# Key product on GpSimd, and three small duties moved from VectorE to ScalarE and GpSimd, in a recurrence and expert kernel

## The diff under test

The second exponential of a key tile, exp(k + u - c), becomes the first one, exp(k - c), times exp(u), a tensor_scalar on GpSimd; the denominator's scan writes a buffer of its own instead of running in place, as the product reads its input. The row statistics of the last four tiles are formed by ScalarE with two passes each, a mean and a sum of squared differences. ScalarE copies the initial values of the scans. The squares for the second normalization take the row sum in place of the mean, and the negative mean is formed by GpSimd.

```diff
--- before.py
+++ after.py
@@ -110,7 +110,6 @@
         half = sb("half", [P, CT], F32)
         shift = sb("shift", [P, CT], F32)
         minus_c = sb("minus_c", [P, CT], F32)
-        u_minus_c = sb("u_minus_c", [P, CT], F32)
         ebonus = sb("ebonus", [P, CT], F32)
         mask = sb("mask", [P, RB * SEG], F32)
         decay = sb("decay", [P, CT, RB * SEG], F32)
@@ -131,6 +130,8 @@
         bn = sb("bn", [P, GB, 6], F32)
         mv = sb("mv", [P, TILES, 2], F32)
         lnv = sb("lnv", [P, TILES], F32)
+        nmean = sb("nmean", [P, GB], F32)
+        dsq = sb("dsq", [P, GB], F32)
         rstd = sb("rstd", [P, TILES], F32)
         nmr = sb("nmr", [P, TILES], F32)
         sm = sb("sm", [P, TILES], F32)
@@ -182,6 +183,7 @@
         vn = arena_v[:, :].rearrange("p (n c) -> p n c", c=C)
         ek = arena_t[:, 0:TU].rearrange("p (k n) -> p k n", k=CT)
         s1, eav, sv = [arena_t[:, TU + i * TP:TU + (i + 1) * TP].rearrange("p (k n) -> p k n", k=CT) for i in range(3)]
+        sums = stage1[:, :, :].rearrange("p k f -> p (k f)")[:, 0:3 * RB * SEG].rearrange("p (a n) -> p a n", a=3)
         x2n = arena_s[:, 0:2 * C].rearrange("p (a c) -> p a c", a=2)
         junk = arena_s[:, 2 * C:3 * C]
 
@@ -248,6 +250,8 @@
 
         bn_done = sem("bn_done")
         mv_ready = sem("mv_ready")
+        mean_done = sem("mean_done")
+        dsq_done = sem("dsq_done")
         lnv_done = sem("lnv_done")
         rstd_ready = sem("rstd_ready")
         nmr_ready = sem("nmr_ready")
@@ -257,6 +261,7 @@
         k1_ready = sem("k1_ready")
         keys_ready = sem("keys_ready")
         v_used = sem("v_used")
+        v0_ready = sem("v0_ready")
         sv_ready = sem("sv_ready")
         s1_ready = sem("s1_ready")
         num_done = sem("num_done")
@@ -502,12 +507,21 @@
             def padded(buf, j):
                 return buf[:, j, :].rearrange("p (b n) -> p b n", n=SEG)
 
+            def bonus_keys(u):
+
+                j = u % CT
+                pool.wait_ge(k1_ready, u + 1)
+                if u == 0:
+                    pool.wait_ge(c_bonus, 5)
+                nc.gpsimd.tensor_scalar(rows_of(ek, j), padded(s1, j)[:, :, 1:SEG], ebonus[:, j:j + 1], None,
+                                        ALU.mult).then_inc(keys_ready, 1)
+
             def denominator(u):
 
                 j = u % CT
                 pool.wait_ge(keys_ready, u + 1)
                 pool.wait_ge(s1_ready, u + 1)
-                nc.gpsimd.tensor_tensor(rows_of(ek, j), rows_of(ek, j), padded(s1, j)[:, :, 0:T],
+                nc.gpsimd.tensor_tensor(rows_of(ek, j), rows_of(ek, j), padded(sums, u % 3)[:, :, 0:T],
                                         ALU.add).then_inc(den_done, 1)
 
             def ratio(u):
@@ -520,6 +534,9 @@
                                         ALU.mult).then_inc(y_done, 1)
 
             def second_norm(t):
+                pool.wait_ge(x1_ready, t + 1)
+                nc.gpsimd.tensor_scalar(nm[:, t:t + 1], sm[:, t:t + 1], -1.0 / C, None, ALU.mult).then_inc(nm_ready, 1)
+                pool.wait_ge(nm_ready, t + 1)
                 pool.wait_ge(rs2_ready, t + 1)
                 wait(pool, x2T_ready, t - 1)
                 nc.gpsimd.tensor_scalar(x2n[:, t % 2, :], xa[:, t, :], nm[:, t:t + 1], rs2[:, t:t + 1],
@@ -560,6 +577,8 @@
                 nc.gpsimd.tensor_tensor(out, plus, minus, op).then_inc(xf_ready, 1)
 
             for s in range(STEPS):
+                if at(s, LAG_STATES) is not None:
+                    bonus_keys(at(s, LAG_STATES))
                 if at(s, LAG_RATIO) is not None:
                     ratio(at(s, LAG_RATIO))
                 if at(s, LAG_NORM) is not None:
@@ -603,11 +622,28 @@
             act.dma_start(b1rows[:, :], b1.rearrange("e (k p) -> (e k) p", p=P)).then_inc(d_gate, 16)
             act.wait_ge(c_pool, 6 + E)
 
+            def statistics(j):
+
+                t = (NG - 1) * GB + j
+                if j == 0:
+                    act.wait_ge(d_x[NG - 2], 16)
+                wait(act, dsq_done, j)
+                nc.scalar.activation(junk, xa[:, t, :], ACT.Identity, scale=-1.0 / C,
+                                     accum_out=nmean[:, j:j + 1]).then_inc(mean_done, 1)
+                act.wait_ge(mean_done, j + 1)
+                nc.scalar.activation(junk, xa[:, t, :], ACT.Square, bias=nmean[:, j:j + 1],
+                                     accum_out=dsq[:, j:j + 1]).then_inc(dsq_done, 1)
+
             def first_rstd(g):
 
-                act.wait_ge(mv_ready, g * GB + GB)
-                nc.scalar.activation(lnv[:, g * GB:(g + 1) * GB], mv[:, g * GB:(g + 1) * GB, 1],
-                                     ACT.Ln, bias=eps[:, 0:1]).then_inc(lnv_done, 1)
+                if g < NG - 1:
+                    act.wait_ge(mv_ready, g * GB + GB)
+                    nc.scalar.activation(lnv[:, g * GB:(g + 1) * GB], mv[:, g * GB:(g + 1) * GB, 1],
+                                         ACT.Ln, bias=eps[:, 0:1]).then_inc(lnv_done, 1)
+                else:
+                    act.wait_ge(dsq_done, GB)
+                    nc.scalar.activation(lnv[:, g * GB:(g + 1) * GB], dsq[:, :],
+                                         ACT.Ln, bias=eps[:, 0:1], scale=1.0 / C).then_inc(lnv_done, 1)
                 act.wait_ge(lnv_done, g + 1)
                 nc.scalar.activation(rstd[:, g * GB:(g + 1) * GB], lnv[:, g * GB:(g + 1) * GB],
                                      ACT.Exp, scale=-0.5).then_inc(rstd_ready, 1)
@@ -626,16 +662,24 @@
                 nc.scalar.activation(s1[:, j, :].rearrange("p (b n) -> p b n", n=SEG)[:, :, 1:SEG],
                                      psK[j % 2].rearrange("p (b n) -> p b n", n=T), ACT.Exp,
                                      bias=minus_c[:, j:j + 1]).then_inc(k1_ready, 1)
-                nc.scalar.activation(ek[:, j, :], psK[j % 2], ACT.Exp, bias=u_minus_c[:, j:j + 1]).then_inc(keys_ready, 1)
+
+            def starting_state(u):
+
+                j = u % CT
+                act.wait_ge(vT_ready, u + 1)
+                wait(act, num_done, u - CT + 1)
+                nc.scalar.activation(sv[:, j, :].rearrange("p (b n) -> p b n", n=SEG)[:, :, 0],
+                                     psV[j % 2].rearrange("p (b n) -> p b n", n=T)[:, :, 0],
+                                     ACT.Copy).then_inc(v0_ready, 1)
 
             def variance_and_inverse(t, u):
 
 
                 if t is not None:
-                    act.wait_ge(nm_ready, t + 1)
+                    act.wait_ge(x1_ready, t + 1)
                     wait(act, sq_done, t)
-                    nc.scalar.activation(junk, xa[:, t, :], ACT.Square,
-                                         bias=nm[:, t:t + 1], accum_out=ssq[:, t:t + 1]).then_inc(sq_done, 1)
+                    nc.scalar.activation(junk, xa[:, t, :], ACT.Square, scale=-float(C),
+                                         bias=sm[:, t:t + 1], accum_out=ssq[:, t:t + 1]).then_inc(sq_done, 1)
                 if t is not None and t > TILES - 6:
                     high(t - (LAG_HIGH - LAG_RESIDUAL))
                 if u is not None:
@@ -645,7 +689,7 @@
                 if t is not None:
                     act.wait_ge(sq_done, t + 1)
                     nc.scalar.activation(lnv2[:, t:t + 1], ssq[:, t:t + 1], ACT.Ln,
-                                         bias=eps[:, 0:1], scale=1.0 / C).then_inc(lnv2_done, 1)
+                                         bias=eps[:, 0:1], scale=1.0 / C ** 3).then_inc(lnv2_done, 1)
                 if u is not None:
                     act.wait_ge(lnd_done, u + 1)
                     nc.scalar.activation(den, den, ACT.Exp, scale=-1.0).then_inc(r_ready, 1)
@@ -681,7 +725,7 @@
                                  ACT.Copy).then_inc(c_g3, 1)
             nc.scalar.activation(b1T[:, :, :].rearrange("p e f -> p (e f)"), psM[:, 128:256],
                                  ACT.Copy).then_inc(c_ready, 1)
-            act.wait_ge(c_bonus, 5)
+            act.wait_ge(c_bonus, 4)
             nc.scalar.activation(ebonus[:, :], bonus[:, :], ACT.Exp).then_inc(c_bonus, 1)
             first_rstd(1)
             for s in range(STEPS):
@@ -692,9 +736,13 @@
                     keys(at(s, 0))
                 if at(s, LAG_LOW) is not None and at(s, LAG_LOW) < ACT_LOWS:
                     low(at(s, LAG_LOW))
+                if at(s, 0) is not None:
+                    starting_state(at(s, 0))
                 g, j = s // GB + 1, s % GB
                 if g < NG:
                     first_norm(g * GB + j)
+                if GB - 1 <= s < 2 * GB - 1:
+                    statistics(s - (GB - 1))
                 if g + 1 < NG and j == 3:
                     first_rstd(g + 1)
                 if at(s, LAG_INVERSE) == TILES - 1:
@@ -887,31 +935,28 @@
 
             def minus_mean(g):
                 dve.wait_ge(rstd_ready, g + 1)
+                if g == NG - 1:
+                    nc.vector.tensor_tensor(nmr[:, g * GB:(g + 1) * GB], nmean[:, :],
```

(44 more changed lines are left out.)

## What the kernel has to compute

```python
def _wkv(time_decay, time_first, k, v):       # per batch row; k, v are (8, 256, 512)
    w, u = -exp(time_decay), time_first
    for each time step:                       # running sums aa, bb, with maximum pp
        ww = u + kt
        q = maximum(pp, ww)
        y_t = (exp(pp - q) * aa + exp(ww - q) * vt) / (exp(pp - q) * bb + exp(ww - q))
        q2 = maximum(pp + w, kt)
        aa = exp(pp + w - q2) * aa + exp(kt - q2) * vt
        bb = exp(pp + w - q2) * bb + exp(kt - q2)
        pp = q2

def _ffn(x):                                  # 2048 tokens, top 2 of 8 experts for all tokens
    logits = x @ gate_w.T
    _, sel = top_k(logits.sum(axis=0), 2)
    rw = softmax(logits[:, sel], axis=1)
    h = gelu(einsum('nd,kdf->knf', x, w1[sel]) + b1[sel])
    y = einsum('knf,kfd->knd', h, w2[sel]) + b2[sel]
    return einsum('nk,knd->nd', rw, y)

x = x + _wkv(time_decay, time_first, layernorm(x), ctx_2048)
x = x + _ffn(layernorm(x))
```

## Where the time went without the edit

| what | value |
|---|---|
| time, median of 3 | 753.27 us (752.98 to 753.62) |
| profiled execution: its time, its span | 752.92 us, 751.1 us |
| busy share of the span: TensorE, VectorE, ScalarE, GpSimd | 93%, 66%, 52%, 14% |
| busy from 60 to 80 us: TensorE, VectorE, ScalarE, GpSimd | 12.51, 19.86, 19.06, 13.39 us |
| busy from 80 to 100 us: the same | 12.22, 17.25, 15.18, 16.07 us |
| busy from 140 to 160 us: the same | 20.00, 19.73, 8.21, 3.31 us |

### Profiler output for the unedited kernel

The page is one execution under the profiler, slowest core; times in us unless marked ns, Lnnn a source line. Parts: engine busy times, 40 slices in busy tenths (PEclk is TensorE's granted clock), DMA queues, the critical chain, the costliest instruction groups (busy, mean ns, idle before and its releaser), DMA issues.

```text
span 751.1 us, 9814 instructions
## 1 busy us (share of the span) xinstructions
PE 697.7 (93%) x3386; PEld 337.5 (45%) x3386; DVE 493.9 (66%) x827; ACT 387.0 (52%) x633; POOL 106.6 (14%) x113
## 2 busy tenths in 40 slices
PE   3365679999999999999999999999999999999998
PEld 3254454444444444444444444444444444444443
DVE  6999877997756765576556655765566566444443
ACT  5679757565446543654365446443654456443430
POOL 6456760202000200020002000200011000000000
PEclk9989679999999999999999999999999999999999
DMA  9300015101100300030003000300011000000112
GB/s 329 123 2 1 0 36 162 57 0 57 57 1 0 113 1 0 2 113 0 1 1 113 0 1 1 112 0 0 0 65 46 0 0 0 1 1 0 57 71 98
DMA packets 17108, 30.44 MB, mean 41 GB/s; under 512 B 800, under 2 KB 2984, under 8 KB 17072
## 3 DMA queue, kind: packets, MB, share of 16 engines
q1 hardware_dynamic: 16896, 29.89, 11.4%
q10 hardware_dynamic: 176, 0.09, 0.0%
HBM read 25.78 MB, written 4.19 MB: 40 GB/s over the span
## 4 chain that ended last, share of the span: by engine, by line
PE 85%; DVE 10%; issue 2%; DMA 1%; ACT 1%; POOL 0%; SPq 0%; DVEq 0%; POOLq 0%
PE ps L1576 15%; PE ps L1574 15%; PE ps L1575 15%; PE ps L1600 11%; PE ps L1604 11%; PE ps L1602 11%; DVE arena_t L919 3%; DVE arena_t L929 2%; PE ps L1515 1%; PE ps L1517 1%; PE ps L1516 1%; DVE ps L909 1%; DMA xa<-in_x_dram 1%; DVE bn L882 1%; DVE xa L936 1%
## 5 line engine op out<-in xcount | busy, mean ns | idle before, releaser
L1574 PE MATMUL ps<-arena_y,arena_v 128*128 128x512 f16 x512 | 194.2, 379 | 0.0
L1576 PE MATMUL ps<-arena_y,arena_v 128*128 128x512 f16 x512 | 194.2, 379 | 0.0
L1575 PE MATMUL ps<-arena_y,arena_v 128*128 128x512 f16 x512 | 194.1, 379 | 0.0
L1300 DVE SCALAR_TENSOR_TENSOR arena_v<-arena_t,scale,arena_v 128x512 f16<-128x512 f32 x112 | 86.4, 771 | 118.1 <-ACT arena_v L823 118.1
L1249 DVE SCALAR_TENSOR_TENSOR xa<-ps,rwd,xa 128x512 f32<-128x512 f32 x128 | 95.7, 748 | 66.3 <-PE ps L1576 65.8
L819 ACT ACTIVATE arena_t<-arena_t,bias,gsc 128x512 f32<-128x512 f32 x84 | 67.8, 808 | 100.7 <-DVE arena_t L1336 53.3
L823 ACT ACTIVATE arena_v<-arena_t,scale 128x512 f16<-128x512 f32 x112 | 80.8, 722 | 5.1
L1574 PEld LDWEIGHTS ps<-arena_y,arena_v 128*128 128x128 f16 x512 | 50.1, 98 | 60.8 <-DVE arena_v L1215 0.3
L1576 PEld LDWEIGHTS ps<-arena_y,arena_v 128*128 128x128 f16 x512 | 50.0, 98 | 60.5
L1575 PEld LDWEIGHTS ps<-arena_y,arena_v 128*128 128x128 f16 x512 | 50.0, 98 | 60.3
L578 POOL TENSOR_TENSOR arena_s<-stage 128x512 f32<-128x512 f32 x7 | 8.9, 1269 | 371.8 <-DMA stage<-in_L_ffn_w_dram 340.7
(11 more groups left out here) (220 smaller groups left out, 1126.5 us busy)
## 6 DMA issues: line engine op xcount, KB each, us to landing
stage<-in_L_ffn_w_dram SPq DMA_DIRECT2D x15, 1024.0 KB, 5.0
arena_v<-in_ctx_dram SPq DMA_DIRECT2D x4, 1024.0 KB, 13.8
out_dram<-xa SPq DMA_DIRECT2D x16, 256.0 KB, 2.0
xa<-in_x_dram SPq DMA_DIRECT2D x3, 1024.0 KB, 11.5
xa<-in_x_dram SPq DMA_DIRECT2D x4, 256.0 KB, 3.3
stage<-in_L_ffn_w_dram SPq DMA_DIRECT2D x4, 256.0 KB, 3.6
b2b<-in_L_ffn_b_dram SPq DMA_DIRECT2D x2, 256.0 KB, 7.5
b1rows<-in_L_ffn_b_dram ACTq DMA_DIRECT2D x1, 64.0 KB
```

The costliest lines, as they stand in the source:

```text
L1300: nc.vector.scalar_tensor_tensor(hl[:, n, f, :], g32[:, slot, :], scale[:, par, HID:HID + 1], hh[:, n, f, :], ALU.mult, ALU.subtract).then ...
L1574: nc.tensor.matmul(psB[t], hid_h, w2h[:, par, f, :], start=(f == 0), stop=False)
L1575: nc.tensor.matmul(psB[t], hid_h, w2l[:, par, f, :], start=False, stop=False)
L1576: last = nc.tensor.matmul(psB[t], hid_l, w2h[:, par, f, :], start=False, stop=(f == FT - 1))
```

## Forecast, written ahead of the run

VectorE was taken to bound the recurrence stage, from about 18 to 90 us, and TensorE what follows. 753.27 - 5.4 (work off VectorE) + 0.4 (means on GpSimd) = 748.3 us, range 746.8 to 751.5.

## Measured

Slower: a run takes 1.3% more time than it did.

| | before | after |
|---|---|---|
| time, median | 753.44 us (752.98 to 753.98) | 763.79 us (763.42 to 764.73) |
| span of the profiled execution | 751.1 us | 762.6 us |
| first scan of a value tile starts | 14.69 us | 14.65 us |
| the same of the last channel tile | 85.99 us | 94.01 us |
| sum of the logits starts | 107.15 us | 118.01 us |

The kernel became slower by a ratio of 1.0133 (95% interval 1.0121 to 1.0146). The table splits it: the loop between the first and the last scan grew from 71.30 to 79.36 us, the drain of the pipeline behind it from 21.16 to 24.00 us, and all that follows by 0.6 us.

What follows compares the result with a forecast made beforehand.

Steps and rivals of the forecast that it cites:

- At the price of its other one-input passes, about 0.77 us, the product fits.: GpSimd in each recurrence step: the keys' product, at about 0.77 us, fits into 1.49 us of idle time awaiting VectorE's scan.
- the rival: GpSimd's product costs 1.58 us, its step about 4.8 us: kernel near 754.5 us, or 751 with less drag; slower given 0.06.
- VectorE sets the pace, and the change takes 5.4 us off it.: Recurrence stage, about 18 to 90 us: copies and means save 2.4 us of VectorE, statistics of four tiles 3.0 us.
- The mean takes 0.4 us back after the last scan.: After 90 us: the means stand in GpSimd's chain of normalizations and take back some 0.4 us.
- ScalarE trades an exponential for small work and stays under VectorE's step.: ScalarE swaps some 0.57 us a step for a tiny copy and, in four early steps, two passes; under about 4.37 us.

## Afterwards

### Why the prediction was wrong

The prediction was 748.3 us, from 753.27, and the kernel took 763.8. The main cause is the product of the keys on GpSimd: with the product alone moved there the kernel took 763.9 us against 753.7 before, and with the product alone put back on ScalarE it took 754.3. The product costs twice what was assumed, and it fills a gap in which GpSimd and VectorE's scan of the denominator hold each other up; GpSimd's step grew to 5.7 us, where a step of the loop had been 4.56, and the loop took GpSimd's pace.

- **"At the price of its other one-input passes, about 0.77 us, the product fits."** The prediction had GpSimd take the product into 1.49 us of idle time in each step. This is the step that failed, in its price and in the room that it counted on.

- The price: the product took 1.57 us, because here a tensor_scalar of one operation takes twice as long on GpSimd as one of two operations. Written with a second operation, over the same elements, it took 0.775 us. The trace of before had both prices, 1.58 us for the decay's pass of one operation and 0.77 us for the normalization of two; the prediction took the wrong one as the likely case and named the right one as the rival.

- The room: the 1.49 us that GpSimd sat idle in a step were not free. VectorE's scan of the denominator, 1.20 us with two inputs in SBUF, runs in just that gap, which leaves some 0.3 us. A GpSimd instruction that starts under the scan is held until about the scan's end, and a scan that starts under a ratio ends 1.1 us behind the ratio's end, nearly its full length; only the later part of the long product leaves a scan alone. Once the product filled the gap, each step of GpSimd from 50 to 98 us had a collision: the scan grew to as much as 2.27 us, the product to 2.59 us and the small instruction that forms the negative mean, one element a partition, to 1.14 us. With the scan's second input in PSUM all of these went back, to 1.19, 1.57 and 0.22 us, and the kernel, which then leaves the denominator's sum out, took 755.0 us in place of 763.8.

- Either trouble by itself was enough to lose the gain: 757.0 us with the cheap product and the collisions, 755.0 with the dear product and no collisions, 749.95 with neither, each against 753.7 to 754.4 before. This is also why the rival in the prediction, which had the price right and forecast 751 to 754.5 us, was too small: it had GpSimd's step at about 4.8 us. With the dear product and no collisions the step measured 4.91 us, and the time, 755.0, is near the rival's; with the collisions the step was 5.7 us.

- **VectorE sets the pace, and the change takes 5.4 us off it.** The size held, the pace did not. In the kernel without the two troubles of GpSimd (product in two operations, scan reading PSUM) the loop from the first to the last scan fell from 71.30 to 66.09 us, 5.2 us, and the kernel took 749.95 us against 754.39. In the kernel as changed GpSimd set the pace.

- The clue stood in the trace of before. Its timeline has a small GpSimd instruction under the scan, beside another of the same form in the clear:

```profile
15.87 1.21 DVE L923 TENSOR_TENSOR_SCAN arena_t<-decay,arena_t 128x514 f32<-128x514 f32 x1
...
16.04 1.06 POOL L545 TENSOR_TENSOR gres<-gT,g 128x32 f32<-128x32 f32 x1
...
17.46 0.24 POOL L549 TENSOR_TENSOR gres<-gres,g 128x32 f32<-128x32 f32 x1
```

  An instruction of the same form and size takes 1.06 us where it starts inside the scan, ending within 0.02 us of the scan's end, and 0.24 us after it. The rest of the loop shows no such record: each denominator waits for the end of the scan, and GpSimd was idle under it.

- **The mean takes 0.4 us back after the last scan.** Not settled. The drain, from the last scan to the sum of the logits, grew by 0.6 us with both troubles of GpSimd removed, from 21.16 to 21.75; but it grew to 21.76 as well with the product alone moved, where the mean stayed on VectorE, so the 0.6 us are not shown to be the mean's. In the kernel as changed the drain grew by 2.8 us; how much of that is the mean, late ratios, or TensorE at a lower granted clock (0.50 from 80 to 100 us, 0.74 before) was not taken apart.

- **ScalarE trades an exponential for small work and stays under VectorE's step.** This held: with both troubles of GpSimd removed VectorE paced the steps at about 4.36 us, and ScalarE was busy for 17.7 of the 20 us from 60 to 80 us. The trade is needed, though. With the second exponential kept and the statistics and the copy added, ScalarE's step was 4.56 us from 26 to 46 us; that, and collisions of GpSimd's normalization with the scan later on, left 754.3 us in place of 749.95.

### What to carry to other kernels

Before work is moved to an engine with idle time, look at what the other engines run in that gap: here idle time of GpSimd under a VectorE scan with two SBUF inputs was no room, and filling it slowed both. Take the price from the row with the same form, operation count included, and where a dearer row of the same form stands in the trace, let it be the likely case. When an engine of a pipeline passes from waiting to full, its whole step has to be summed with its collisions, because every engine behind it then takes its pace.

### What the runs showed of the hardware that was not expected

A GpSimd tensor_scalar of one operation took 1.57 us over 128x512 float32, and of two operations, each with a column of SBUF, 0.775 us on the same input and output; why was not tried. The Trainium skill, in GPSIMD Engine Reference, section 3.1 Elementwise — side-by-side cycle accounting, gives 769 ns for 512 elements as the best case of a loop; the pass of two operations agrees with its 0.775 us, and the pass of one operation took about twice that.

A VectorE scan with two SBUF inputs and a GpSimd instruction shut each other out. A scan of 1.20 us that started 0.01 us behind a GpSimd ratio took 2.27 us and ended 1.1 us behind the ratio's end; a mean of one element a partition, 0.22 us in the clear, took 1.13 us and ended within 0.02 us of the scan's end. The one-operation product did not hold the scan to its own end: four scans that started 1.05 us or more into a product of some 1.57 us took their usual 1.20 us. A scan with one input in SBUF and one in PSUM ran at 1.19 us in all 16 records, beside a GpSimd that was busy for 17.7 to 19.6 us of each 20.
